# Attention scores in two fp32r parts, two heads side by side on half of TensorE's rows each

## What was changed

q and k are cut into two fp32r parts instead of three bf16 parts. A score product has three products of parts, 48 rows (50 with the rows of the maxima), and two heads lie on rows 0 to 63 and 64 to 127 of one tile; their products are issued one after the other, into different PSUM banks. A search entry covers both heads and takes two side banks; small pieces of one or two pairs share a bank and one maximum, so a group has 19 entries and 38 maxima in place of 48. The mask comes as two products of 64 rows. Copies of turned sums, of turned outputs and of the rows of maxima go from VectorE to ScalarE, and the multiplication by the norm goes to GpSimd. The side banks are counted by one semaphore each. The core of the diff:

```diff
-PARTS = 3
-Q_ORDER = (0, 0, 0, 1, 1, 2)
-K_ORDER = (0, 1, 2, 0, 1, 0)
+PARTS = 2
+Q_ORDER = (0, 0, 1)
+K_ORDER = (0, 1, 0)
 PRODUCTS = len(Q_ORDER)
 LANES = PRODUCTS * HEAD
 ROWS = LANES + PARTS
+TILE_ROWS = P // 2
 SIDE = 3
-LOOK = (4,) * 12
-LOOK_FIRST = (0, 4) + (6,) * 4 + (7,) * 2 + (6,) * 3 + (4,)
-
-
-
-SEARCHES = [(hd, i, h) for hd in range(GROUP) for i in range(SEQ_BLOCKS) for h in range(i // HB + 1)]
+AHEAD = 12
+LOOK = (4, 4, 2, 2, 4, 4, 4, 2, 4, 4, 2, 2)
+LOOK_FIRST = (0, 4, 4, 4, 4, 6, 6, 6, 4, 4, 4, 4)
+
+
+def sought_keys(i, h):
+    return min(HALF, (i + 1) * P - h * HALF)
+
+
+def one(p, i, h):
+    return [(p, i, h)], sought_keys(i, h)
+
+
+def both_pairs(i, h):
+    return [(p, i, h) for p in range(2)], sought_keys(i, h)
+
+
+SEARCHES = [
+    one(0, 3, 0), one(0, 4, 0), one(0, 2, 0), one(0, 5, 0), one(0, 6, 0), one(0, 7, 0), both_pairs(1, 0),
+    one(0, 7, 1), one(0, 6, 1), one(1, 3, 0), one(1, 4, 0), ([(0, 0, 0), (1, 0, 0), (0, 4, 1), (1, 4, 1)], P),
+    one(1, 5, 0), one(1, 2, 0), one(1, 6, 0), one(1, 7, 0), both_pairs(5, 1), one(1, 7, 1), one(1, 6, 1)]
 
 
...
-    k.k0 = ctx.enter_context(nc.sbuf_tensor("k0", [ROWS, GROUP, T], BF16))
-    k.top = ctx.enter_context(nc.sbuf_tensor("top_scores", [P, HALVES, GROUP, SEQ_BLOCKS], F32))
+    k.q0 = ctx.enter_context(nc.sbuf_tensor("q0", [P, 2, T], F32R))
+    k.k0 = ctx.enter_context(nc.sbuf_tensor("k0", [P, 2, T], F32R))
+    k.top = ctx.enter_context(nc.sbuf_tensor("top_scores", [P, HALVES, 2, 2, SEQ_BLOCKS], F32))
     k.v_out = nc.alloc_semaphore("p_v_out")
     k.qk0_in = nc.alloc_semaphore("qk_in0")
+    k.ones_in = nc.alloc_semaphore("ones_in")
...
+def rows_of(a, first, count):
+    return slice(a * TILE_ROWS + first, a * TILE_ROWS + first + count)
+
+
+def load_ones(sp, k, kk):
+
+    for a in range(2):
+        for s in range(PARTS):
+            sp.dma_start(kk[rows_of(a, LANES + s, 1), :, :].rearrange("s p (i t) -> s (p i) t", t=P).bitcast(F32),
+                         k.ones_rows[:]).then_inc(k.ones_in, 16)
 
 
...
-
-def seek(nc, k, q, kk, bank, n):
-
-    hd, i, h = SEARCHES[n]
-    keys = keys_sought(i, h)
-    last = nc.tensor.matmul(bank[:, 0:keys], q[0:LANES, hd, i * P:(i + 1) * P],
-                            kk[0:LANES, hd, h * HALF:h * HALF + keys], start=True, stop=(i // HB != h))
+            for a in range(2):
+                sp.dma_start(dst[rows_of(a, n * HEAD, HEAD), :, :].bitcast(F32),
+                             src.rearrange("x (p a r) n -> x p a r n", p=2, a=2)[:, :, a, :, :]
+                             .rearrange("x p r n -> r (x p) n")).then_inc(arrived, 16)
+
+
+def seek(nc, k, q, kk, banks, n):
+
+    pieces, keys = SEARCHES[n]
+    last = [None, None]
+    for m, (p, i, h) in enumerate(pieces):
+        for a in range(2):
+            some = rows_of(a, 0, LANES)
+            last[a] = nc.tensor.matmul(banks[a][:, m * keys:(m + 1) * keys], q[some, p, i * P:(i + 1) * P],
+                                       kk[some, p, h * HALF:h * HALF + keys], start=(m == 0),
+                                       stop=(i // HB != h), skip_group_check=True)
+    p, i, h = pieces[0]
     if i // HB == h:
-
-        last = nc.tensor.matmul(bank[:, keys - P:keys], k.ident_bf[:], k.mask[:], start=False, stop=True)
+        for first in (0, P // 2):
+            for a in range(2):
+                some = rows_of(a, 0, TILE_ROWS)
+                width = P - first
+                out = banks[a][:, 0:len(pieces) * keys].rearrange("q (m n) -> q m n", n=keys)
+                last[a] = nc.tensor.matmul(
+                    out[:, :, keys - width:keys], k.pick[some, P // 2 - first:P // 2 - first + P],
+                    k.mask[some, 0:width].unsqueeze(1).broadcast_to([TILE_ROWS, len(pieces), width]),
+                    start=False, stop=(first > 0), skip_group_check=True)
     return last
 
 
-def keep_largest(nc, k, bank, n):
-    hd, i, h = SEARCHES[n]
-    return nc.vector.reduce_max(k.top[:, h, hd, i:i + 1], bank[:, 0:keys_sought(i, h)], AX_X)
+def keep_largest(nc, k, bank, n, a):
+
+    pieces, keys = SEARCHES[n]
+    p, i, h = pieces[0]
+    r = i - h * HB
+    if len(pieces) == 1:
+        return nc.vector.reduce_max(k.top[:, h, a, p, r:r + 1], bank[:, 0:keys], AX_X)
+    if len(pieces) == 2:
+        return nc.vector.reduce_max(k.top[:, h, a, :, r], bank[:, 0:2 * keys].rearrange("q (m n) -> q m n", n=keys),
+                                    AX_X)
+    return nc.vector.reduce_max(k.top[:, :, a, :, r],
+                                bank[:, 0:4 * keys].rearrange("q (h m n) -> q h m n", h=2, n=keys), AX_X)
 
...
-        parts = [sb(f"p_parts{tile}", [P, PARTS, T], BF16) for tile in range(TILES)]
-        rest = [sb(f"p_rest{u}", [P, HALF]) for u in range(4)]
+        SLOTS = 4
+        parts = [sb(f"p_parts{u}", [P, PARTS, HALF], F32R) for u in range(SLOTS)]
+        raw = [sb(f"p_raw{u}", [P, HALF]) for u in range(4)]
...
-            def low_parts(b):
-                for n, (c, which, h) in enumerate(units):
-                    pool.wait_ge(mid_made, b * UNITS + n + 1)
-                    tile = parts[n // HALVES]
-                    nc.gpsimd.tensor_tensor(tile[:, 2, h * HALF:(h + 1) * HALF], rest[n % 4][:],
-                                            tile[:, 1, h * HALF:(h + 1) * HALF], ALU.subtract).then_inc(low_made, 1)
-
...
+                    if not fresh or n >= SLOTS:
+                        act.wait_ge(parts_out[n % SLOTS], b * (16 * (UNITS // SLOTS)) + n // SLOTS * 16)
+                    nc.scalar.mul(parts[n % SLOTS][:, 0, :], qk_ps[n % 4][:],
                                   SCALE[which]).then_inc(high_made, 1)
-                    if n >= 2:
-                        mid_part(b, n - 2)
-                for n in range(UNITS - 2, UNITS):
-                    mid_part(b, n)
                 if not fresh:
                     act.wait_ge(v_out, 16 * PAIRS * b)
                 for pair in range(PAIRS):
...
-            def split(b, n, fresh):
+            def split(b, n):
 
                 c, which, h = units[n]
-                tile = parts[n // HALVES]
+                part = parts[n % SLOTS]
                 dve.wait_ge(high_made, b * UNITS + (n + 1))
-                if not fresh:
-                    dve.wait_ge(low_made, b * UNITS + (n - 3))
-                nc.vector.scalar_tensor_tensor(rest[n % 4][:], qk_ps[n % 4][:], SCALE[which],
-                                               tile[:, 0, h * HALF:(h + 1) * HALF],
+                nc.vector.scalar_tensor_tensor(part[:, 1, :], qk_ps[n % 4][:], SCALE[which],
+                                               part[:, 0, :].bitcast(F32),
                                                ALU.mult, ALU.subtract).then_inc(rest_made, 1)
...
@@ -1150,15 +1182,17 @@
             pe.wait_ge(w_copied, len(w_t))
             pe.wait_ge(w_split, len(w_rest))
 
-            def search(first, count):
-
-                for n in range(first, first + count):
-                    if n == 0:
-                        pe.wait_ge(k.qk0_in, 16 * 2 * PRODUCTS)
-                        pe.wait_ge(turned_split, B * PAIRS)
-                    if n >= 2:
-                        pe.wait_ge(found, n - 1)
-                    seek(nc, k, k.q0, k.k0, search_ps[n % 2], n).then_inc(sought, 1)
+            def search(n):
+
+                if n >= len(SEARCHES):
+                    return
+                if n == 0:
+                    pe.wait_ge(k.qk0_in, 16 * 4 * PRODUCTS)
+                    pe.wait_ge(turned_split, B * PAIRS)
+                else:
+                    pe.wait_ge(found, n * 2)
+                for last in seek(nc, k, k.q0, k.k0, search_ps, n):
+                    last.then_inc(sought, 1)
 
             def sequence(b, final=False):
...
+        def places(kind, ring):
+            return [ring.take() for _ in range(2 if kind in ("search", "early") else 1)]
 
...
+            def send_rows(place, g):
+
+                sp.wait_ge(side_used[place.bank], place.used)
+                n = TOP_ROWS // ROW_LOADS
+                for a in range(2):
+                    for s in range(PARTS):
+                        first = (a * PARTS + s) * n
+                        sp.dma_start(q[g][rows_of(a, LANES + s, 1), :, :].rearrange("s p (i t) -> s (p i) t", t=P).bitcast(F32),
+                                     top_rows[first:first + n, :].bitcast(F32)).then_inc(rows_in, 16)
+
+            def group(g, ring, look=2, left=True, post=False, send=True):
+
...
+            def scale_heads(halves, n, of):
+
+                pool.wait_ge(norm_made, halves + 1)
+                nc.gpsimd.tensor_tensor(
+                    ao[:, n * HB:(n + 1) * HB, of * GROUP * HEAD:(of + 1) * GROUP * HEAD]
+                    .rearrange("p t (h d) -> p t h d", h=GROUP),
+                    back[:, :, :, 0:HEAD], norm[:].unsqueeze(3).broadcast_to([P, HB, GROUP, HEAD]),
+                    ALU.mult).then_inc(ao_made, 1)
+
...
+            def side_result(kind, n, G, place):
+
```

(181 more changed lines are left out.)

331 lines of the change are left out of this document (139 added, 192 removed).

## The computation

```python
def proj(W):
    return jnp.einsum('btc,oc->bto', x, W).reshape(b, t, h, hd).transpose(0, 2, 1, 3) * inv_sqrt_c
k, q, v = proj(W_key), proj(W_query), proj(W_value)
scores = jnp.einsum('bhqd,bhkd->bhqk', q, k) * hd ** (-0.5)
scores = jnp.where(causal, scores, -jnp.inf)
weight = jax.nn.softmax(scores, axis=-1)
out = jnp.einsum('bhqk,bhkd->bhqd', weight, v)
out = out.transpose(0, 2, 1, 3).reshape(b, t, h * hd)
out = jnp.einsum('bto,po->btp', out, W_proj) * W_proj.shape[-1] ** (-0.5)
```

## Where the time went without the edit

| | before |
|---|---|
| time, median of 3 runs | 1257.16 us (1256.84 to 1258.49) |
| span of the profiled execution | 1256.9 us |
| TensorE busy, share of the span | 1001.6 us, 80% |
| VectorE busy | 886.6 us, 71% |
| ScalarE busy | 555.0 us, 44% |
| GpSimd busy | 426.2 us, 34% |
| VectorE: maxima, attention (L853), 128x128 to 128x512 | 360.2 us in 720, mean 551 ns |
| ScalarE: exponentials (L1379) | 301.4 us in 384, mean 813 ns |
| TensorE: search products (L843), 96 rows, bf16 | 219.6 us in 720, mean 334 ns |
| TensorE: scores for the exponentials (L1548), 99 rows, bf16 | 191.3 us in 768, mean 332 ns |
| TensorE: probabilities times v (L1533), f32 | 165.3 us in 1536, mean 502 ns |
| TensorE: mask products (L847), bf16 | 105.2 us in 480, mean 222 ns |
| GpSimd: third part of q and k (L977) | 38.8 us in 32, mean 1224 ns |

### Profiler output for the unedited kernel

The page is one execution under the profiler, slowest core; times in us unless marked ns, Lnnn a source line. Parts: engine busy times, 40 slices in busy tenths (PEclk is TensorE's granted clock), DMA queues, the critical chain, the costliest instruction groups (busy, mean ns, idle before and its releaser), DMA issues. The chain is left out here.

```text
span 1256.9 us, 25292 instructions
## 1 busy us (share of the span) xinstructions
PE 1001.6 (80%) x6549; PEld 597.6 (48%) x6550; DVE 886.6 (71%) x2171; ACT 555.0 (44%) x913; POOL 426.2 (34%) x682
## 2 busy tenths in 40 slices
PE   4519999928886799998999979999988534999970
PEld 2217777726754234343344434444334313877760
DVE  5776666638897588886788758887852876666644
ACT  3414444315544356653566536664664211434430
POOL 2744565533333022221122112221221463555540
PEclk8659999968998799999999989999999765999995
DMA  8712111233875954442144444440000751121117
GB/s 276 227 37 89 62 64 63 63 114 110 290 233 179 152 80 69 69 69 44 27 69 70 67 70 65 70 70 4 19 18 1 227 175 55 64 64 63 63 55 267
DMA packets 91208, 121.67 MB, mean 97 GB/s; under 512 B 11088, under 2 KB 61296, under 8 KB 90864
## 3 DMA queue, kind: packets, MB, share of 16 engines
q1 hardware_dynamic: 78640, 95.85, 32.3%
q0 software_dynamic: 7488, 20.46, 5.3%
q10 hardware_dynamic: 4992, 4.22, 1.0%
HBM read 76.32 MB, written 43.78 MB: 96 GB/s over the span
## 5 line engine op out<-in xcount | busy, mean ns | idle before, releaser
L853 DVE TENSOR_REDUCE top_scores<-side 128x1 f32<-128x128 f32 x720 | 360.2, 551 | 91.7 <-PE side L847 64.7
L1379 ACT ACTIVATE p_v<-s_ps 128x1024 f32<-128x1024 f32 (+3 forms) x384 | 301.4, 813 | 233.1 <-PE s_ps L1548 230.8
L1362 POOL TENSOR_SCALAR_AFFINE_SELECT p_v<-p_v 128x256 f32<-128x256 f32 x256 | 104.0, 407 | 457.0 <-ACT p_v L1379 456.7
L843 PE MATMUL side<-k,q 96*128 96x128 bf16 x720 | 219.6, 334 | 27.6 <-DMA k<-k_parts 8.8
L1548 PE MATMUL s_ps<-q,k 99*128 99x512 bf16 (+3 forms) x768 | 191.3, 332 | 12.4 <-issue 5.6
L1533 PE MATMUL sum_ps<-p_v,v 128*32 128x512 f32 (+3 forms) x1536 | 165.3, 502 | 1.6 <-POOL p_v L1362 1.3
L843 PEld LDWEIGHTS side<-k,q 96*128 96x128 bf16 x720 | 68.4, 97 | 200.5 <-DVE top_scores L853 141.5
L644 ACT CAST h_high<-h_cols 128x256 fp32r<-128x256 f32 x156 | 63.4, 407 | 154.1 <-DVE h_cols L696 146.2
L696 DVE TENSOR_SCALAR h_cols<-h_cols_ps,b_t 128x128 f32<-128x128 f32 x312 | 88.0, 344 | 60.7 <-PE h_cols_ps L761 60.7
L847 PE MATMUL side<-mask,ident_bf 128*128 128x128 bf16 x480 | 105.2, 222 | 0.0
L597 POOL DMA_INDIRECT x_rows<-xn_tok,x_token x78 | 78.2, 1003 | 65.2 <-POOL x_token L588 55.0
(11 more groups left out here) (190 smaller groups left out, 1672.0 us busy)
## 6 DMA issues: line engine op xcount, KB each, us to landing
raw<-in_L_ffn_W_dram SPq DMA_DIRECT2D x64, 256.0 KB, 3.5
q<-q_parts SPq DMA_DIRECT2D x96, 128.0 KB, 4.6
k<-k_parts SPq DMA_DIRECT2D x96, 128.0 KB, 7.0
xn_tok<-xn SPq DMA_DIRECT2D x16, 512.0 KB, 3.7
v_rows<-p_v SPq DMA_DIRECT2D x16, 512.0 KB, 8.2
v<-v_rows SPq DMA_DIRECT2D x16, 512.0 KB, 8.7
q_parts<-p_parts SPq DMA_DIRECT2D x8, 768.0 KB, 3.6
k_parts<-p_parts SPq DMA_DIRECT2D x8, 768.0 KB, 4.3
```

The costliest lines, as they stand in the source:

```text
L843: last = nc.tensor.matmul(bank[:, 0:keys], q[0:LANES, hd, i * P:(i + 1) * P], kk[0:LANES, hd, h * HALF:h * HALF + keys], start=True, stop= ...
L853: return nc.vector.reduce_max(k.top[:, h, hd, i:i + 1], bank[:, 0:keys_sought(i, h)], AX_X)
L1362: nc.gpsimd.affine_select(out=probs[t % 2][:, p, :, 0:P], in_=probs[t % 2][:, p, :, 0:P], compare_op=ALU.is_ge, fill=0.0, base=0, pattern= ...
L1379: nc.scalar.activation(probs[t % 2][:, p, :, 0:n], s_ps[p][:, :, 0:n], ACT.Exp).then_inc(probs_made[p], 1)
```

## On the chip

The kernel now needs 6.7% more time.

The changed kernel takes 1345.13 us in the median of 5 runs (1327.49 to 1347.79), the kernel before beside it 1256.84 us (1253.27 to 1258.49). The ratio is 1.0674 (95% interval 1.0640 to 1.0708): 6.7% slower. The profiled execution of after has a span of 1325.3 us, 68.4 us over that of before. It is the shortest of the five: its mean granted TensorE clock is 0.863, that of the others 0.841 to 0.843 (before: 0.903). Runs that lie more than 1.5% above the fastest of the same kernel (here 1347.79 us) are left out of the ratios, while the medians and ranges take all runs.

A forecast was written before the change was run, and what follows sets the result against it. VectorE was taken to bound the attention groups after the change. 60 us at most from 14 groups, less 12 for ScalarE's copies, plus 8 and 2 elsewhere, gave 58 us saved: 1199 us, range 1160 to 1238.

The forecast's parts named there:

- VectorE is the bound and falls by 4 us of 28, groups then take 30.5 us in place of 35: Attention groups with searches: VectorE, at 24 us plus waits, sets the length; 60 us at most saved over 14 groups.
- TensorE loses 5 to 7 us of work in a group: Attention: search and other scores, 7.7 us each in a group, both fall to about 5 as two heads run together.
- A pair of 512 columns was forecast at 0.24 us: Score products: two heads on half the rows cost at most the time of one, about 0.24 us for 512 columns.
- Waits on the banks of 5 to 6 us: Attention groups: a search needs two of three banks, so TensorE starts the next only after a maximum ends; 5 to 6 us.
- The way to the slower side that the prediction named: Attention: searches wait out their two maxima, in-order TensorE delays exponentials; groups of 37 us, 1285 us; chance of slower 0.09.
- The last two groups and the start give back about 8 us, `project` 2 us: Outside the 14 groups with searches: last two groups and attention start save about 8 us, `project`, held by VectorE, 2.
- ScalarE's copies take back 12 us: Attention: ScalarE's new copies, some 1.5 us in a group, stand between exponentials and take back, say, 12 us.

## Review

### Why the prediction was wrong

Main cause: a search entry takes two of three PSUM banks before TensorE issues anything, so TensorE and VectorE wait for each other in turn, and with these waits TensorE's clock is at half speed for longer. This is shown for 41 of the 77 us by which the kernel was slower once TensorE no longer waited, ahead of its first scores, for rows of ones that only later groups need. With the search issued head by head, each head waiting for its own bank and handing it on by itself, and nothing else changed, the kernel fell from 1333 us (1310 to 1337) to 1293 us (1280 to 1306; before: 1256 us). About half of the 41 us, an estimate, are the waits themselves: an execution of each at nearly the same mean clock (0.871 and 0.870) took 1309.7 and 1290.4 us, and at equal clock a group was 0.8 to 1.4 us longer with both banks taken at once. The rest went with the clock: in the profiled executions the time at half speed among the exponentials fell from 208 to 158 us, which at 0.36 us for each (below) makes 18 us, an estimate. Behind the first two groups it was 102 to 123 us in three profiled kernels that take both banks at once, 58 to 82 us in three that take them head by head, and 21 us before.

What is left, 36 us, I put down to the clock, by an estimate and not by a run, and to a longer `project`. In the profile of the head-by-head kernel the exponentials' stretch was 39.8 us longer than before, with 123 us more at half speed; at the 0.36 us measured for each these make 44 us, an estimate. Its groups at full clock are as long as before, 31.0 us. Why its clock is lower than before is not shown.

- **VectorE is the bound and falls by 4 us of 28, groups then take 30.5 us in place of 35.** This step failed. Over the first 14 groups VectorE's busy time fell from 28.1 to 25.6 us a group, and the group got longer, 35.9 to 38.1 us in the mean; without output projection it was 26.3 to 24.4 us busy, in 31.0 and then 33.3 to 34.3 us. So VectorE was not what set the length. TensorE, which works through a fixed order, was nearer to it, busy in 30.2 of the 31.0 us, and 4 us of products added to each group of the changed kernel made the groups grow by 4 us or more. That TensorE's order was the bound before is argued from this. In the head-by-head kernel both engines were less busy (TensorE 29.0 us, VectorE 23.6 us) and the group still took 31.0 us.
- **TensorE loses 5 to 7 us of work in a group.** The mechanism was right and the term mis-sized. Two heads do run together: a lone pair of 512 columns takes 0.50 us, where the pair one after the other took 0.60 us; at 256 columns it is 0.38 us either way. TensorE's busy time in a group at full clock fell from 30.2 to 27.1 us (both banks at once, the copies back on VectorE), 3.1 us, and to 29.0 us head by head. A pair of 512 columns was forecast at 0.24 us, bounded by weight loads of 0.12 us. The next product followed most search pairs only after 0.30 to 0.44 us, and after 0.24 us in 19 of 147, where the weights had been loaded behind running products. An fp32r weight load took 0.18 us where a bf16 one took 0.10 us. The Trainium skill, "TensorE: Matmul & The Clock Gate", section "Measured speedup vs the span model", puts each further tile of a pack at about 4 ns. The trace agrees: the two products of a pair start 3 to 4 ns apart. What the pair costs beyond that lies in each product, 0.50 us in a lone pair, 0.39 us where the weights were already loaded.
- **Waits on the banks of 5 to 6 us.** The wait was named, with VectorE idle, and it was mis-sized: 9.9 us in the changed kernel's group at a clock of 0.90 (34.3 us less 24.4 us busy), 9.0 us at 0.95, against 4.7 us before. The way to the slower side that the prediction named (each search waits out its maxima, and TensorE delays the exponentials, with groups of 37 us and 1285 us in all) is what happened, at a chance of 0.09, but without the clock and the start: groups took 38.1 us and the kernel 1345 us.
- **The clock was left out.** Within the exponentials' stretch the clock was at half speed for 35 us before and 129 us after. In one run, neighbouring groups of equal work took 48 us at 0.51 and 31 us at 1.00, 0.36 us lost for each at half speed; 94 us more of it make 34 us, an estimate, of the 41.3 us that the groups lost in the profiled execution. Part of that comes with the bank waits: of the groups without output projection away from the start and from the loop's end, all were at 0.90 to 0.95 in the changed kernel, most at 1.00 head by head. The clock also falls in gaps. It fell at 626.7 us, while TensorE idled 3.8 us at the end of the loop's body. The kernel before has that gap too (2.7 us), but it was at half speed for 10 us there and the changed kernel for 31 us. With one bf16 product of 128 rows and 512 columns more for each search entry, the groups between the first and the last were at 0.98 or more, but for the two behind the loop's end. The Trainium skill, "TensorE: Matmul & The Clock Gate", section "What's actually happening", says that the low clock is the default and that TensorE's activity releases it. The traces agree: behind a similar idle stretch at the start of the attention the clock stays at half speed for 24 us with the work of before, and for 61 us with the changed kernel's products and waits (its wait for the ones put later).
- **The last two groups and the start give back about 8 us, `project` 2 us.** All three cost time in the profiled execution. The last two groups took 60.9 us in place of 51.4, with 20.5 us at half speed; the forecast took them as free of searches, but in the kernel before the last but one has 33 maxima (16.4 us). `project` lost 8.3 us. Another 17.7 us went between the start of the attention and its first exponential, with TensorE standing 24.9 us until rows of ones for later groups had landed. Waiting for them after the first group gave 12 us in the median, since a longer stretch at half clock took part of it.
- **ScalarE's copies take back 12 us.** This does not show: with the copies on VectorE again the kernel took 1331 us against 1333 us.

Open: whether half-filled rows or fewer columns lower the clock, as both changed together; what makes `project` longer (the head-by-head kernel starts the attention about 10 us later than before); and what the multiplication costs that moved to GpSimd, which no run put back. TensorE waited 12.9 us for GpSimd's masks in the changed kernel, 1.3 us before. A kernel that keeps its three banks one by one and its old products was not tried with the shorter list of maxima.

### What to carry to other kernels

Before shortening an engine's work, see what sets the length of the stretch. Here TensorE, in a fixed order, was busy for 30.2 of 31.0 us, and time taken from VectorE bought nothing. Take buffers one at a time when they are fewer than twice what one step takes, for an engine that works in order stops for the second one. And count TensorE's clock among the costs: a group here took 48 us in place of 31, and the kernel with fewer waits had less time at half speed.

### What the runs showed of the hardware

- Two fp32r products on the row halves, into different banks, run together: they start 3 to 4 ns apart and take 0.50 us for both at 512 columns, or 0.39 us with their weights already loaded, against 0.60 us for two bf16 products on the same rows. A weight load took 0.18 us in fp32r and 0.10 us in bf16.
- The granted clock differs between executions of one program: 0.863 and 1327.5 us, 0.842 and 1345.1 us, for the changed kernel. The kernel before keeps 0.903 to 0.907 and 1253.1 to 1259.5 us.
- Products in an idle stretch of 4.5 us ahead of a group did not keep its clock up (0.60); products within it did in part (0.73).
